# Graph network kernel: GpSimd's gathers kept at most eight tiles ahead of the sums, in place of twelve

**Profiler page.** One profiled execution on the slowest core, in us unless ns is written; L12 is line 12 of the kernel. 1 busy time (PEld: TensorE's weight loads), 2 busy tenths in 40 slices (PEclk: granted clock), 3 DMA queues, 4 the chain that ended last, 5 costly groups with the idle time before them and its releaser, 6 DMA issues. The chain is left out here.

```text
span 2325.5 us, 45000 instructions
## 1 busy us (share of the span) xinstructions
PE 1745.7 (75%) x10632; PEld 1392.2 (60%) x10632; DVE 1981.3 (85%) x7624; ACT 1286.2 (55%) x3317; POOL 1656.0 (71%) x1944
## 2 busy tenths in 40 slices
PE   0000899998996999999998888888886666666666
PEld 0000666666664677777775777777775555565555
DVE  7988666665664899999997999999996899999999
ACT  4888444444442111111111677777775899899997
POOL 5566777777774777777774777777775777777774
PEclk9999999999997999999999999999998799999999
DMA  6787799988885889889986899999997588888886
GB/s 217 254 291 247 220 274 279 271 259 262 260 256 176 228 255 255 252 248 254 253 254 203 235 260 258 256 261 260 259 258 212 148 210 208 203 211 206 210 212 172
DMA packets 617783, 552.65 MB, mean 238 GB/s; under 512 B 75377, under 2 KB 578391, under 8 KB 617488
## 3 DMA queue, kind: packets, MB, share of 16 engines
q1 hardware_dynamic: 374064, 311.88, 45.2%
q0 software_dynamic: 52160, 108.53, 20.8%
q10 hardware_dynamic: 191296, 129.32, 17.2%
HBM read 342.48 MB, written 207.75 MB: 237 GB/s over the span
## 5 line engine op out<-in xcount | busy, mean ns | idle before, releaser
L703 POOL DMA_INDIRECT rows<-tab,idx x1190 | 1142.8, 960 | 417.2 <-issue 346.0
L703 POOL DMA_INDIRECT rows<-tab_c,idx x401 | 384.6, 959 | 142.5 <-issue 111.6
L807 ACT ACTIVATE sage<-bank,b_low 128x512 f32<-128x512 f32 x196 | 134.8, 688 | 530.3 <-PE bank L972 448.0
L945 PE MATMUL bank<-mask,rows 128*128 128x256 f32 (+1 forms) x1960 | 385.2, 344 | 38.1 <-DMA rows<-tab,idx 36.0
L1392 DVE TENSOR_SCALAR mask<-iota,dcol 128x256 f32<-128x256 f32 (+1 forms) x1203 | 409.5, 370 | 0.3
L945 PEld LDWEIGHTS bank<-mask,rows 128*128 128x128 f32 x1960 | 338.6, 194 | 86.2 <-issue 38.3
L1411 DVE TENSOR_TENSOR bank<-bank,sage 128x512 f32<-128x512 f32 x196 | 137.1, 700 | 224.4 <-issue 214.3
L1020 PE MATMUL bank<-rows,mask 128*128 128x128 f32 x1568 | 221.0, 285 | 86.3 <-DMA rows<-tab,idx 79.8
L1020 PEld LDWEIGHTS bank<-rows,mask 128*128 128x128 f32 x1568 | 199.7, 195 | 136.9 <-issue 104.9
L1053 PE MATMUL bank<-ident,mask 128*128 128x128 f32 x784 | 135.4, 298 | 159.3 <-ACT mask L871 158.5
L758 ACT ACTIVATE sage<-sage,nmr,rstd 128x128 f32<-128x128 f32 x392 | 171.8, 485 | 95.7 <-DVE nmr L1356 92.0
(11 more groups left out here) (229 smaller groups left out, 3454.5 us busy)
## 6 DMA issues: line engine op xcount, KB each, us to landing
sage<-inv_d SPq DMA_DIRECT2D x392, 128.0 KB
turned<-sage ACTq DMA_DIRECT2D x392, 128.0 KB
tab<-sage ACTq DMA_DIRECT2D x392, 128.0 KB
sage<-turned SPq DMA_DIRECT2D x392, 128.0 KB
tab_c<-sage ACTq DMA_DIRECT2D x196, 132.0 KB
own_w<-tab_c SPq DMA_DIRECT2D x196, 132.0 KB, 2.6
tab<-sage SPq DMA_DIRECT2D x49, 512.0 KB, 3.5
xin<-tab SPq DMA_DIRECT2D x196, 128.0 KB
```

Source lines behind the costliest of these rows:

```text
L703: eng.indirect_dma_start(out=rows[:, s.win[w], 0:width], out_offset=None, in_=table, in_offset=bass.IndirectOffsetOnAxis(ap=idx[:, s.w + w ...
L945: m = eng.matmul(to[:, a:b], rows[:, g.win[w], 0:D], mask[:, g.mw[w], c:c + b - a], start=(n == 0), stop=(n == 4))
```

**Starting point.**

- median of 3 runs: 2327.25 us (2325.34 to 2328.76)
- profiled execution, its own time: 2327.32 us
- its span: 2325.5 us
- busy: TensorE, VectorE, ScalarE, GpSimd: 1745.7, 1981.3, 1286.2, 1656.0 us
- gathers of the layers, issued at L703: 1190, 960 ns each
- gathers of the attention, issued at L703: 401, 959 ns each
- idle time of GpSimd ahead of L703 put down to "issue": 457.6 us, 1497 times, longest 0.9 us
- first and last start of the sums, layers 1 and 2 (L945): 236.2 and 1251.9 us
- the same, layer 3 (L1020): 1274.6 and 1779.5 us

**Task.**

```
edge_index = stack([src, dst])
h = relu(layernorm(x))
# three layers (SAGE), l = 0..2:
#   agg = segment_sum(h[src], dst) / degree
#   h   = leaky_relu(agg @ Wl.T + b + h @ Wr.T, 0.01)
x = x + h
h = relu(layernorm(x)) @ W
# attention, over all edges and one more loop for each node:
#   e     = leaky_relu((h @ att_src)[src] + (h @ att_dst)[dst], 0.2)
#   alpha = softmax of e over the edges of each target node
x = x + segment_sum(h[src] * alpha, dst) + bias
```

**Change tried.** For tile t of layers 1 to 3 GpSimd waits until the sums of tile t-8 are done, where it waited for those of t-12; the first eight tiles of a layer wait for no sums. In the attention it waits, beside the weighted sum of tile t-12, for the turned scores of tile t-8. The ring has twelve slots as before, and the six tiles gathered ahead of layer 1 are as they were.

```diff
 DEEP = 12
+LEAD = 8
 GRING = UNROLL // SG
...
                     if not s.there or (ph == 1 and s.t < SOON):
                         return
                     if ph <= LAYERS:
-                        wait(eng, S["agg_done"], ka + s.t - DEEP + 1)
+                        wait(eng, S["agg_done"], ka + s.t - LEAD + 1 if s.t >= LEAD else 0)
                     else:
+                        wait(eng, S["zm_done"], s.t - LEAD + 1)
                         wait(eng, S["pv_done"], s.t - DEEP + 1)
                     if s.i is not None:
                         eng.sem_inc(S["turn"], 1)
```

**Outcome.** New time over old: 1.0050, so close to no change.

| | before | after |
|---|---|---|
| median of 8 runs each, taken together | 2325.47 us | 2337.18 us |
| lowest, highest | 2323.15, 2328.76 | 2335.02, 2340.17 |
| profiled execution, its own time | 2327.32 us | 2334.48 us |
| its span | 2325.5 us | 2332.7 us |

The ratio is 1.0050 with an interval of 1.0039 to 1.0061: the change costs 9 to 14 us, and 11.7 us by the medians.

What follows compares the result with a forecast made beforehand. GpSimd's stream of gathers was taken to pace the kernel where the change acts. Eight gathers moved behind layer 1's first sums, 8 x 1.25 = 10.0 us, with nothing elsewhere: 2327.2 + 10.0 = 2337.2 us, range 2333.5 to 2340.5.

Steps and rivals of the forecast that it cites:

- GpSimd's stream sets the end of layer 1: Layer 1: gathers follow one another about every 1.25 us and the layer ends on them, so later gathers are paid for.
- eight gathers of 1.25 us are 10.0 us: Start of layer 1: GpSimd stops after four gathers instead of twelve; eight move behind the first sums, costing 10.0 us.
- nothing happens elsewhere: Layers 2, 3 and attention: no loss expected, as the new waits are already met or never end last.
- equal gaps of 0.30 us with and without a wait: Attention: the added wait never ends last, and gaps between gathers are 0.30 us with or without a wait in them.
- The other side: End of layer 1: slack lets the sums catch up on late gathers; under 3 us remain, about 2329 us.

**Why the prediction was right.**

The prediction was that the kernel would take 2337.2 us, 10.0 us more, and it took 2337.18 us (ratio 1.0050, 1.0039 to 1.0061). The mechanism was shown. That the number agrees to 0.02 us is luck: the kernel before took 2325.47 us by eight runs and not the 2327.2 us from which the prediction started, so the measured loss is 11.7 us, 1.7 us more than the 10.0 us that were forecast. The forecast loss lies within the interval of 9 to 14 us.

**The main cause.** In layer 1 GpSimd starts its own gathers with tile 6 at 223 us, while TensorE finishes the first sums only at 240 us. With twelve tiles allowed, GpSimd fills that time with twelve gathers and is stopped for 1.99 us; with eight it issues four and is stopped for 12.53 us. The eight gathers left over, 1.25 us each, are issued later, and layer 1 ends with the sums behind its last gather. With this tighter wait on tiles 8 to 11 of layer 1 alone, and all else as before, the kernel lost 7.8 us (ratio 1.0033, 1.0021 to 1.0046). With all the rest of the change and these tiles left alone it lost 2.0 us (1.0012, 1.0002 to 1.0021).

**Step: GpSimd's stream sets the end of layer 1.** Right. The last gather of layer 1 moved from 710.1 to 720.1 us, the first gather of layer 2 from 732.3 to 740.3 us, and the last sums waited for gathered rows before (2.81 us) and after (0.66 us). (That the first gather moved by 8.0 us and not by 10.0 is mostly TensorE: the last sums of layer 1 took 3.48 us in the trace of before, at a granted clock of 0.66, and 1.98 us after.) In the traces of eight kernels the last gather of the layer came at 711.2 us on average where twelve tiles were free at its start (three kernels), at 714.4 with ten, at 719.9 with eight (three kernels), at 724.4 with six. The profile of before hinted at this: within the layers GpSimd's idle time ahead of a gather is 0.3 us each time but for the first stops, and nearly all of it is "issue", so the engine has no spare time with which to make up a stop, although its busy share is only 71%.

**Step: eight gathers of 1.25 us are 10.0 us.** Right in sum, with two corrections that the traces show. Taking all stops of GpSimd in layer 1 beyond the usual 0.30 us, they are 1.7, 3.7 and 2.8 us with twelve tiles free and 12.2, 13.8 and 13.3 us with eight: 10.4 us more. Against that, three of the gathers that run between 227 and 232 us in the old place took 1.28, 1.09 and 1.11 us in place of 0.94, so the move gave 0.7 us back. From first to last gather the layer grew by 9.4 us on average (488.3 to 497.7 us).

**Step: nothing happens elsewhere.** Right in its outcome as far as the runs tell, with a remainder, and wrong in one of its reasons. In layers 2 and 3 no trace shows a stop of GpSimd above the 0.3 us between two gathers. The reason is the lead itself: in the trace of before, counted at the start of each tile's gathers, GpSimd was up to 11 tiles ahead of the finished sums early in layer 1, but at most 4 ahead in layer 2 and 3 in layer 3, where the new wait allows 7. The wait added to the attention cost nothing that the timing shows when it was put in alone (ratio 1.0000, 0.9990 to 1.0009). But the prediction's reason, equal gaps of 0.30 us with and without a wait, holds only where the wait is already met. Where GpSimd was stopped by the weighted sum, its next gather started 0.27 us behind that sum's end with one wait and 0.78 us behind it with two. From layer 2's first gather to the end of the span before took 1593.2 us and after 1592.4 us. But the change without the start of layer 1 was 0.02 to 0.21% slower, just outside what I had allowed, and the full change cost 11.7 us where the traces place 8 us ahead of layer 2. The change without the attention's wait came out at a ratio of 1.0039 (1.0025 to 1.0052), which overlaps with both. Whether 1 to 4 us are lost in the rest of the change, these longer gaps among them, or are scatter of the timing stays open.

**The other side.** Slack at the end of layer 1, which would have left under 3 us of loss, was the way in which the forecast could fail. The traces show none: slack would shorten the time from layer 1's last gather to layer 2's first as the last gather comes later, and that time is 20.1 to 22.2 us with twelve tiles free, 20.3 with ten, 20.3 to 21.9 with eight and 20.7 with six. With six tiles 14.8 us were lost, where twelve moved gathers sum to 15.0. With ten the timing may look like slack: 2.3 us lost where four gathers sum to 5.0, ratio 1.0011 (1.0002 to 1.0020); in the trace layer 1's last gather came 3.2 us later than the mean with twelve. The likelier reading, argued from the traces and not shown by a run, is a second stop that I did not see coming: tile 14 waits for the second pair of sums, and in two of three traces with twelve tiles free GpSimd was stopped there for 3.25 and 1.44 us. With ten tiles GpSimd reaches tile 14 five microseconds later and is not stopped.

A page of the Trainium skill bears on how a wait can cost this much. "DMA: Bandwidth & Descriptors", section "Anatomy of one DMA — SWDGE (gpsimd) path", states that the DMA engines do not wait on semaphores and that any such wait happens on the issuing sequencer before dispatch. The traces agree: while GpSimd stood at tile 8's wait for 12.53 us, none of the later gathers was issued either.

**What to carry to other kernels.**

Where an engine issues work without a pause all through a stage, a limit on how far it may run ahead is not judged by the lead in the steady part but at the stage's start, while its consumer has not begun: there the work that it is no longer allowed was lost nearly one for one and not caught up (with four tiles less 7.8 and 11.7 us for 10.0, with six less 14.8 us for 15.0; with two less only 2.3 us for 5.0). As an estimate for a stage whose end the issuer sets, count the instructions that stand between the issuer's start and the consumer's first result, and multiply those beyond the limit by their pitch (start to start, not the busy time). A wait that is already met when the engine comes to it cost nothing here: the gap between gathers is 0.30 us with it and without it. A second wait ahead of one that was not yet met did lengthen a gap, by 0.5 us each time.

**What the hardware showed beyond that.**

- The start of layer 1 is not the same in each execution. The second ten products of TensorE took between 1.91 and 3.62 us in the eight traces: 1.91 us at a granted clock of 1.00 (2.4 GHz) in that of before, and 3.62 us at 0.50 (1.2 GHz) in two others (the tighter wait at the start alone, and the change without it), where TensorE had been idle for 3.2 to 3.6 us ahead of them for a load. In those two GpSimd, which waited for these sums, was stopped for another 2.85 and 3.25 us. The Trainium skill, "TensorE: Matmul & The Clock Gate", section "Part 1: The HAM clock gate (the "warmup" mystery)", states that the number of slow matmuls at a start varies from run to run of the same kernel; the traces agree as far as two kernels with the same waits up to this point can tell, the one before and the change without the start of layer 1, with 1.91 and 3.62 us for the same ten products.
- The very first ten products took 3.78 us in the trace of before, twice the later 1.91 us, although the granted clock reads 1.00 over them; in the eight traces they took 2.73 to 3.79 us. What lengthens them was not tried. They matter here, since GpSimd's stop ends with them.
- A gather that follows a wait not yet met starts later if a second wait, already met, stands ahead of that one. By the modelled ends of TensorE's products it started 0.27 us behind the end of the weighted sum in eleven places of four kernels without the added wait, and 0.78 us behind it in nine places of two kernels with it. At tile 44 all three kernels with the added wait show a gap of 0.61 to 1.68 us, although the weighted sum had ended before GpSimd's last gather did; what makes it was not tried.
- Executions of the kernel before spread from 2320.93 to 2328.57 us (22 runs), 0.33%. On the other occasion they spread from 2324.54 to 2333.56 us (15 runs). A loss of one gather's pitch, or of four, is near the limit of what five rounds resolve.
